# Node rows of the edge-block steps on ScalarE alone, and an earlier embedding table, in a two-layer graph network kernel

### Which function is being tuned?

```python
x = layernorm(x + L0(x, edge_index, W_qkv, b_qkv, W_ff, b_ff))
x = layernorm(x + L1(node_type, x, src, dst, edge_weight, edge_attr, embed_table, W_dist, b_dist, W_comb, b_comb))

# L0: attention per receiver
qkv = x @ W_qkv.T + b_qkv
att = einsum('mhd,mhd->mh', Q[receivers], K[senders]) / sqrt(32)
attention = segment_softmax(att, receivers)
out = segment_sum(attention[:, :, None] * V[senders], receivers) .reshape(N, 256) @ W_ff.T + b_ff

# L1: continuous-filter messages
cut = 0.5 * (cos(edge_weight * pi / 5) + 1) * (edge_weight < 5)
W = (edge_attr @ W_dist + b_dist) * cut[:, None]
agg = segment_sum(embed_table[node_type][senders] * W, receivers)
out = concatenate([x, agg], axis=1) @ W_comb + b_comb
```

### What was edited?

In the edge-block steps ScalarE scales all four node rows, where it scaled three and VectorE the fourth; VectorE only counts its semaphore up. The embedding table's high and low parts are made at g = `LEAD` + 24 in place of `LEAD` + 30.

```diff
--- before.py
+++ after.py
@@ -160,7 +160,6 @@
     sd1 = sb("sd1", [P, SLOTS, ROWS])
     r1 = sb("r1", [P, SLOTS, ROWS])
     yn = sb("yn", [P, SLOTS, ROWS * D])
-    row_sum = sb("row_sum", [P, SLOTS, ROWS])
     junk = sb("junk", [P, ROWS, D])
     ss = sb("ss", [P, SLOTS, ROWS])
     sd2 = sb("sd2", [P, SLOTS, ROWS])
@@ -429,7 +428,7 @@
 
     def split(g):
 
-        return 3 if not relaxed(g + 1) else 2 if g < AFTER + T - B - B // 2 else 1 if g < AFTER + 35 else 0
+        return 4 if not relaxed(g + 1) else 2 if g < AFTER + T - B - B // 2 else 1 if g < AFTER + 35 else 0
 
     def within(b):
 
@@ -1541,16 +1540,6 @@
             after(dve, n_oa, g - SLOTS + 1)
             dve.reciprocal(r2[0:np_, q, 0:nj], sd2[0:np_, q, 0:nj]).then_inc(n_r2, 1)
 
-        def final(g):
-            q = g % SLOTS
-            np_, nj = size(g)
-            dve.wait_ge(n_r2, g + 1)
-            after(dve, n_out[q], 16 * (g // SLOTS))
-            for j in range(split(g), nj):
-                last = dve.tensor_scalar(on[0:np_, q, j * D:(j + 1) * D], yn[0:np_, q, j * D:(j + 1) * D],
-                                         r2[0:np_, q, j:j + 1], None, ALU.mult, ALU.add, accum_out=row_sum[0:np_, q, j:j + 1])
-            last.then_inc(n_od, 1)
-
         def receiver_low(n):
             dve.wait_ge(e_xdc, n + 1)
             dve.wait_ge(e_xdh, n + 1)
@@ -1809,7 +1798,7 @@
             if inside(g - 1) and not relaxed(g):
                 if relaxed(g - 1):
                     dve.wait_ge(n_od, g - 1)
-                final(g - 1)
+                dve.sem_inc(n_od, 1)
             if g == 2:
                 edge_floats()
             if g == 3:
@@ -1824,7 +1813,7 @@
                 dve.wait_ge(s_mix, 2)
                 for k in range(DC):
                     dve.tensor_tensor(mix_lo[:, k, :], w_mix[:, k, :], mix_hi[:, k, :], ALU.subtract).then_inc(s_mix, 1)
-            if g == LEAD + 30:
+            if g == LEAD + 24:
                 table_parts()
             if g - LEAD in MASKS:
                 softmax_step(MASKS[g - LEAD])
```

### What does the profiler show before the change?

One profiled execution on the slowest core, in us unless ns is written; L12 is line 12 of the kernel. 1 busy time (PEld: TensorE's weight loads), 2 busy tenths in 40 slices (PEclk: granted clock), 3 DMA queues, 4 the chain that ended last, 5 costly groups with the idle time before them and its releaser, 6 DMA issues.

```text
span 1071.5 us, 26157 instructions
## 1 busy us (share of the span) xinstructions
PE 1019.5 (95%) x7400; PEld 966.6 (90%) x7400; DVE 927.9 (87%) x2649; ACT 841.5 (79%) x2548; POOL 861.5 (80%) x773
## 2 busy tenths in 40 slices
PE   5889999999999899999999899989999999999993
PEld 4779999999999899999988788879999999999993
DVE  5888888888999899998889899769899999999992
ACT  3877777777777577777798899897888888888883
POOL 5588888888888788888599898776888888888884
PEclk9999999999999899999999899999999999999997
DMA  4876666666666566776566567957666666766741
GB/s 159 296 263 231 231 228 234 237 233 225 227 227 235 182 225 226 237 230 229 183 226 220 187 224 264 308 180 210 177 189 194 193 200 196 196 200 202 203 136 44
DMA packets 121391, 227.30 MB, mean 212 GB/s; under 512 B 33587, under 2 KB 61486, under 8 KB 121184
## 3 DMA queue, kind: packets, MB, share of 16 engines
q1 hardware_dynamic: 104000, 189.54, 53.9%
q0 software_dynamic: 17248, 36.08, 11.2%
HBM read 137.84 MB, written 93.59 MB: 216 GB/s over the span
## 4 chain that ended last, share of the span: by engine, by line
PE 86%; DVE 3%; ACT 3%; issue 2%; SPq 2%; DMA 1%; POOL 0%; DVEq 0%; ACTq 0%; POOLq 0%
PE ps L890 10%; PE ps L1018 8%; PE ps L869 7%; PE ps L929 5%; PE ps L930 4%; PE ps L931 4%; PE ps L883 4%; PE ps L884 4%; PE ps L885 4%; PE ps L1057 4%; PE ps L1028 2%; PE ps L998 2%; PE ps L1030 2%; PE ps L999 2%; PE ps L1000 2%
## 5 line engine op out<-in xcount | busy, mean ns | idle before, releaser
L707 POOL TENSOR_TENSOR zin<-xin,bff_row 128x1024 f32<-128x1024 f32 x98 | 233.0, 2379 | 37.9 <-DVE stat L1504 14.7
L1532 DVE SCALAR_TENSOR_TENSOR yn<-ps,r,bc 128x256 f32<-128x256 f32 x391 | 169.3, 474 | 56.2 <-PE ps L885 35.7
L890 PE MATMUL ps<-w_mix,zT 128*128 128x256 f32 x780 | 184.0, 387 | 7.8 <-ACT zT L1146 5.5
L890 PEld LDWEIGHTS ps<-w_mix,zT 128*128 128x128 f32 x780 | 145.5, 193 | 28.8 <-ACT zT L1146 7.6
L1161 ACT ACTIVATE junk<-yn 128x256 f32<-128x256 f32 x391 | 157.8, 415 | 7.4 <-DVE yn L1532 7.3
L1504 DVE BATCH_NORM_STATS2 stat<-zin 128x6 f32<-128x256 f32 x391 | 135.4, 408 | 1.9 <-issue 1.5
L755 POOL DMA_INDIRECT xd<-in_x_dram,idx x98 | 94.5, 964 | 30.3 <-issue 19.3
L883 PE MATMUL ps<-mix_hi,z_hi 128*128 128x256 f32 x392 | 114.6, 292 | 3.0 <-DVE z_lo L1569 3.0
L785 POOL DMA_INDIRECT out_dram<-oe,idx x98 | 98.0, 1000 | 24.1 <-issue 20.7
L761 POOL DMA_INDIRECT xs<-in_x_dram,idx x98 | 93.5, 955 | 29.6 <-issue 29.6
L749 POOL DMA_INDIRECT ty<-in_node_type_dram,src_i x98 | 95.4, 974 | 26.0 <-issue 25.6
(11 more groups left out here) (225 smaller groups left out, 3557.7 us busy)
## 6 DMA issues: line engine op xcount, KB each, us to landing
xin<-in_x_dram SPq DMA_DIRECT2D x97, 512.0 KB, 4.2
out_dram<-on SPq DMA_DIRECT2D x97, 512.0 KB, 3.0
xd_o<-xdT SPq DMA_DIRECT2D x49, 256.0 KB
v_o<-vT SPq DMA_DIRECT2D x49, 256.0 KB, 2.1
v<-v_o SPq DMA_DIRECT2D x49, 256.0 KB, 2.7
xd<-xd_o SPq DMA_DIRECT2D x49, 256.0 KB, 3.7
abc<-a_o SPq DMA_DIRECT2D x196, 64.0 KB, 2.7
sbc<-same_o SPq DMA_DIRECT2D x49, 128.0 KB
```

The lines of the kernel that those rows point to most:

```text
L707: pool.tensor_tensor(z, xx, bb, ALU.add).then_inc(n_z, 1)
L890: last = mm(ps[0:np_, half(g, j), (j % 2) * D:(j % 2 + 1) * D], zT[:, g % 2, k, j * P:j * P + np_], w_mix[:, k, :], start=k == 0, stop=k = ...
L1532: last = dve.scalar_tensor_tensor(out=yn[0:np_, q, j * D:(j + 1) * D], in0=ps[0:np_, half(g, j), (j % 2) * D:(j % 2 + 1) * D], scalar=r1[0 ...
```

### What were the times without the change?

| what | value |
|---|---|
| time, median of 3 (lowest, highest) | 1071.96 us (1070.2, 1072.56) |
| profiled execution: its time | 1073.24 us |
| profiled execution: span | 1071.5 us |
| TensorE busy | 1019.5 us, 95% |
| VectorE busy | 927.9 us, 87% |
| ScalarE busy | 841.5 us, 79% |
| GpSimd busy | 861.5 us, 80% |
| chain that ended last | TensorE 86%, VectorE 3%, ScalarE 3% |

### What was predicted before the run?

TensorE was taken to bound the edge-block stage. Between a gain of 2 to 3 us if the hold returned and all 5.7 us if not, it took 4.2 us: 1072.0 - 4.2 = 1067.8 us, range 1064 to 1072 us.

### What happened to the run time?

The edit hardly moved the run time (-0.37%).

| | before | after |
|---|---|---|
| time, median of 20 | 1072.26 us (1069.18 to 1074.27) | 1068.82 us (1063.53 to 1071.77) |
| ratio of the times | | 0.9963, 95% interval 0.9954 to 0.9973 |
| profiled execution: its time | 1073.24 us | 1066.98 us |
| profiled execution: span | 1071.5 us | 1064.9 us |

The kernel is faster by 0.37%, about 4.0 us by the ratio and 3.4 us by the medians. The two profiled executions lie 6.6 us apart: that of after was a quick one of its kernel. So the traces tell where time went, the times how much it is as a rule. The times of after fall mostly into two groups: 9 of the 20 lie at 1063.5 to 1067.3 us, and 7 at 1070.8 to 1071.8 us, close to before; the median lies between them.

A forecast was written before the change was run, and what follows sets the result against it.

The forecast's parts named there:

- The first step: Edge-block stage: TensorE is busy all 28.00 us from 283 to 311 us, so ordinary steps neither gain nor lose.
- One step: Table's low half (3.31 us) then mask (1.08 us) on VectorE idle TensorE 3.54 us; with lowered clock, about 5.7 us lost.
- The step that failed: Table moved to a step without a mask: both steps have larger slack, about 1.3 us; the mask alone, 1.08 us, fits.
- That something else held the table, and might come back: Table too small for 3.31 us of arithmetic; if the hold returns on VectorE, overrun about 2.3 us, net gain 2 to 3 us.
- The way to the other side: Changed VectorE and ScalarE streams move a 3 us hold to where TensorE lacks slack: 1074.5 us; chance of slower 0.08.
- the two branches: Table's low half at its new place: as long again, net gain 2 to 3 us; short, all 5.7 us and some tenths.

### Why was the prediction right in its number and wrong in its reason?

- **The first step, that TensorE bounds the edge-block stage and the ordinary step gains and loses nothing: right.** TensorE's step took 9.20 us before and after. Taking the row (0.47 us) off VectorE lengthened its wait for TensorE from 0.80 to 1.22 us; ScalarE's fourth row shortened its wait for the V product from 1.49 to 1.12 us.
- **One step, with the table's low half (3.31 us) and a mask, cost TensorE a stall of 3.54 us and 5.7 us in all: right.** After the change both are gone: TensorE's longest wait between 90 and 520 us is 0.2 us, the trace has 55 matmuls more there, 6.5 us, and the granted clock from 348 to 376 us is 1.00 where it was 0.88.
- **The step that failed: that the gain comes from putting the table in a step without a mask.** The prediction gave both steps enough slack once the table stood in a step without a mask, and counted a gain of 2 to 3 us even if the table stayed long. Moved alone, the table's low half still took 3.10 us and TensorE waited 2.37 us behind it; the mask that stayed took 2.31 instead of 1.08 us, and TensorE waited 1.18 us more; the kernel took 1071.25 us, ratio 0.9990 (0.9980 to 1.0001), so 2.1 us of gain at most by the interval. With the node row moved alone and the table left beside the mask, the low half took 0.42 us and the kernel 1069.15 us, ratio 0.9979 (0.9960 to 0.9998).
- **That something else held the table, and might come back: right, but left unnamed.** It was in the trace that the prediction used, on another engine: GpSimd's add of `zin` ran from 358.26 to 360.66 us, and the low half, begun at 357.65 us, ended at 360.96 us. With that one add put behind four gathers and VectorE's program untouched, the low half took 0.43 us, TensorE's wait fell from 3.54 to 0.63 us and the kernel took 1069.31 us, ratio 0.9974 (0.9960 to 0.9987).
- **The way to the other side, holds at places set by the instruction stream: not so, as far as it was tried.** With an instruction of one column in each place of the old row, the stream as long as before, no hold came back. Holds at new places did come, at the masks when the table was moved alone, but they went by when GpSimd's add ran.
- **The size: 4.2 us forecast, 4.0 us measured by the ratio, 0.9963 (0.9954 to 0.9973).** It was a mean between 2 to 3 us if the hold came back and 5.7 us or more if it did not. The trace shows the second (6.6 us), the median a mixture: 9 of 20 executions took 1063.5 to 1067.3 us and 7 took 1070.8 to 1071.8 us, near before. The agreement owes something to luck, as one of the two branches rested on a cause that wasn't there.

The main cause of the measured outcome: a VectorE instruction that reads two operands from SBUF (the table's low half, `tab` minus its high part) waited for a GpSimd add that reads SBUF too, 3.31 us instead of 0.43 us, and TensorE stood still behind it for 3.54 us. That is shown by the run that moved the add and nothing else. How the change avoids it is read from traces alone: without its row VectorE is 0.4 us earlier in its step and reaches such instructions before GpSimd's add, and GpSimd, which nobody waits for there, does the waiting. With the row moved alone a gather of 0.95 us took 1.47 us beside the mask, the add began 2.27 us behind the low half instead of 0.61 us, and TensorE waited 0.21 us.

This is what the Trainium skill, page "SBUF — State Buffer", section "Who interferes with whom", says: a VectorE instruction with two SBUF inputs contends with a GpSimd instruction that reads SBUF, and "Issue order, not op shape, decides who blocks". The runs agree with the first sentence: the same instruction took 3.31 and 3.10 us where it began 0.61 and 0.43 us ahead of the add's recorded start, and 0.42 or 0.43 us where it began 1.26 us or more ahead. By the recorded starts VectorE came first each time, so they agree with the second only if the add takes hold some time before its recorded start, which is an inference.

What stays open is why the executions after the change spread over 8 us (1063.5 to 1071.8 us) where those before spread over 5 us. Before the stall GpSimd kept a pace of its own: its adds began at 339.81, 349.68 and 358.26 us before, steps of 9.87 and 8.58 us in turn, 9.22 us on average beside TensorE's 9.20 us. So the order of the two engines can slip during a run, and from one execution to another it did: in two kernels with the same instructions up to the table, VectorE's copy of the table began 0.75 us before the add in one profiled execution and 1.72 us after it in the other. But no trace of an execution from the long group was had, and that the spread comes from there is not shown.

Open too is why the kernel with a one-column instruction in place of each old row took only 1062.46 us, ratio 0.9911 (0.9885 to 0.9936) in 4 executions: its edge-block step was 9.15 us instead of 9.20 us, 2.4 us over the stage, which is about half of the 4.9 us by which it leads the change in the same set of runs.

What makes an instruction subject to the hold is settled in part. The run with a one-operand low half had no overlap with the add. But in the trace with the table moved alone, inside one and the same add (359.46 to 361.86 us), a node row that reads one tensor took its usual 0.47 us, and the mask right behind it, which reads two, took 2.31 instead of 1.08 us. The number of operands is not the whole of it: a copy that reads one took 0.85 us instead of 0.29 us beside another add.

### What carries over to other kernels?

An instruction that takes several times what its size explains (3.31 us for 100x256 where 128x512 takes 0.68 us) may be waiting inside its own row of the trace: put the timelines of all engines side by side and look for one that ends just before it does. Before work is moved between engines, try to move the partner of the collision: one GpSimd add put later gave 0.26%, where the whole change gave 0.37%. And a gain that rests on which engine comes first may differ from run to run, so it wants many runs.

### What did the runs show of the hardware that was not expected?

- Where GpSimd's add held up a VectorE instruction with two operands in SBUF, nearly all of that instruction was still to do when the add ended: it (the low half before, the low half and the mask with the table moved alone) ended 0.30, 0.28 and 0.96 us behind the add, and takes 0.43, 0.43 and 1.08 us alone.
- The recorded start of GpSimd's add seems not to be the moment from which it holds VectorE up. The low half begun 0.61 us and 0.43 us ahead of it was held, and would have been over by then; a mask begun 0.87 us ahead (at 320.46 us, before) was not, and the add took 2.48 instead of 2.40 us.
- It goes the other way as well: beside VectorE's masks and table GpSimd's gathers took 1.1 to 1.5 us instead of 0.95 us in the traces with VectorE ahead, and 1.64 us beside the mask that had itself been held.
- The stall had an echo. In the trace of before the granted clock was at half, 1.2 GHz, for some of the time after TensorE's 3.54 us of idling: its mean was 0.66 of full from 361 to 368 us, and 0.87 from 368 to 376 us. After 0.63 us of idling in the same step, with the add put later, it stayed at 1.00 (348 to 376 us), and so it did after 2.37 us of idling with the table moved alone (308 to 316 us).
